# Two graph layers and two expert layers in one kernel: the order of the first graph layer, of its routing, of the beta add and of the early filter pieces is changed

## Chip, cores and metric

One Trainium2 chip, one core. The metric is device microseconds of one execution; the lower the better. All times of the trace are in microseconds (us) from the start of the span unless marked ns.

## What is computed

The input is x, 2048 x 128, and a dense 2048 x 2048 matrix adj with few entries that are not zero. Four layers follow each other, each with a residual:

```python
x = x + elu((A_hat @ layernorm(x)) @ w)              # A = adj + I, A_hat = A * deg^-1/2 on both sides
x = x + moe0(layernorm(x))                           # 16 experts, top 2, relu, biases, then layernorm * gamma + beta
x = x + relu(new_adj @ (h2 @ W_gcn) + b_gcn)         # new_adj: tanh(adj*adj) where adj > 0, 350 largest of a row
x = x + moe1(layernorm(x))                           # 16 experts, top 2, silu(h1) * h2, no biases
```

In the third line h2 is tanh(layernorm(x) @ W_proj + b_proj). In the expert layers each row of x goes to two of 16 experts, and the two results are added with softmax weights. All arithmetic is in float32, and the whole of adj, turned, stays in the tile `adjT` (16 tiles of 128 x 2048) from the load on; the filter tanh(relu(a)^2) of the third line is written over it in place.

## The kernel before

Every engine has its own hand-written program, and semaphores tie them together. So the order of the work is the order of the code.

**Load (L339 to L367, L592 to L602, L807 to L834, L1150 to L1184).** Rows of adj come in 16 blocks of 128 x 2048 through a ring of four (`nat`). For each block t TensorE turns 16 squares of 128 x 128 into four banks, q = 0 to 3 (L1160). VectorE copies the banks of q = 0, 1 into `adjT` (L820) and counts the entries above zero (L816, `nnz`); ScalarE sums the rows (L595, `deg`) and copies the banks of q = 2, 3 (L599). On VectorE a block is: count, two copies. VectorE also takes the statistics of x for each group of four blocks (L788, L791), and GpSimd makes the scales of the rows from these and from `deg` (L553 to L565); VectorE then writes the scaled tokens of the group into `xagg` (L803, `scaled_tokens`), from the second group's first block on.

**Products of the first graph layer.** The output is four groups g of 512 columns, one bank each; a group needs 16 products of 128 x 512, one for each token tile j (L1147). Products whose blocks are there run beside the turning of the next group of blocks: 4, 12 and 20 of them, so 36 of 64 during the load. A call `all_in(g)` first waits for the copies and the scaled tokens of a whole group. Behind the load come the turning of the expert biases b1 (L1323, L834) and then `graph_layer_end(0, ...)` with the 28 other products in order of groups. The last product of a group has the group's own rows ahead of it (L1239, A = adj + I). A list says after how many products which later step of which group comes: `to_token_major` (times w, L1195), `turn_tokens` (L1203), `gate_logits` (L1209), `count_ranks` (L1217, L1220).

**From a group to its routing.** When a group is complete, ScalarE copies its bank out (L610), TensorE multiplies by w, ScalarE makes the two parts of the elu (L625, L626), VectorE adds them to `xres` (L848, L851), takes the layer norm (ends with `shift`, L902), ScalarE writes the normed tokens (`tokens_out`, L634), TensorE turns them, ScalarE copies them (L642), TensorE makes the gate logits, VectorE takes the two best of each token (`gate_group`) and, from counts that TensorE makes, the place of each row (`rank_group`, ends at L892). In `after_aggregation` VectorE runs one group's first half ahead of the second half of the group before it.

**From routing to the slots of layer 0.** As soon as a group's places are known, GpSimd scatters the group's rows into the DRAM buffer `dispatched`, eight indirect transfers a group, 32 in all (L484). When the last group is done, VectorE writes `run_end` (L951) in `runs_and_weights`, makes the weights of the rows there, then plans the slots (`plan_slots`, ends at L947 with `slots_known`) and squares the first eight filter pieces (L967, 1024 columns each). ScalarE waits for `slots_known`, loads registers and then takes the Tanh of these pieces (L659). SyncE fills the 128 rows behind each of the 16 runs (L377) as soon as `run_end` is there, and then waits:

```python
                sp.wait_ge(slots_known[l], 1)
                fl = sp.value_load(flag[0:1, 0:1], min_val=0, max_val=N) if l == 0 else None
                more.append(is_beyond(sp))
                sp.wait_ge(filled[l], 16 * E)
                sp.wait_ge(scattered[l], 16 * K * NT)
```

**The slot loop.** 42 slots of 128 rows follow. For each, SyncE loads the rows (L387) and the expert's first weights (L392), TensorE turns them (L1291) and multiplies (L1282), ScalarE adds the bias and takes the relu (L673), TensorE multiplies again (L1270), VectorE adds the second bias (L1012), GpSimd returns the rows by an indirect transfer (L498). In between, 37 slots each square one piece of 432 columns on VectorE and take its Tanh on ScalarE. GpSimd adds beta to `xres` (L571) between its scatter and its first return.

**Behind the loop.** VectorE squares eight late pieces of 1074 columns (L967), SyncE loads the returned rows (L426) when the returns have landed, and VectorE adds them (`combine`, L978) group by group; the second graph layer follows. Layer 1 of the experts runs through the same functions.

## Time and profile before

| what | value |
|---|---|
| median of 3 runs | 470.48 us (467.67 to 472.01) |
| profiled execution | 468.63 us, its span 466.9 us |
| mean granted TensorE clock | 0.834 of full |
| busy: TensorE, VectorE, ScalarE, GpSimd | 311.7, 281.2, 186.9, 190.7 us |

Of the profiled execution 1.7 us lie outside the span. PE is TensorE, PEld its weight loads, DVE is VectorE, ACT ScalarE, POOL GpSimd, SP SyncE; a q behind an engine's name marks the queue that issues transfers. L12 is line 12 of the kernel before. A row of the timeline has start, duration, engine, line, operation, tiles (written <- read), and in brackets the idle time of its engine just before it and what ended it. Rows that follow each other are merged, with their count behind an x. A TensorE product in float32 shows as two records.

### The profile page before, as it was taken

What the parts mean: (1) busy time and instruction counts of PE and PEld (TensorE: products, weight loads), DVE (VectorE), ACT (ScalarE), POOL (GpSimd) and SP (SyncE); (2) the same over time, 40 slices, a digit from 0 to 9 for tenths busy, and PEclk for the clock granted to TensorE, in tenths of its full rate; (3) what the DMA queues carried; (4) which work ended last, traced back from release to release, by engine and by line L of the source; (5) the groups of instructions that cost most, each with busy time, mean ns of one, the idle gap of its engine ahead of it and who ended that gap; (6) DMA issues with size and microseconds to landing.
All of it is one profiled execution on the core that took longest, in us unless ns stands there. A gap on an engine that the chain in (4) does not pass through costs nothing. (4 is left out here: it accounts for less than half of the span.)

```text
span 466.9 us, 6965 instructions
## 1 busy us (share of the span) xinstructions
PE 311.7 (67%) x1687; PEld 225.4 (48%) x1688; DVE 281.2 (60%) x1028; ACT 186.9 (40%) x401; POOL 190.7 (41%) x229
## 2 busy tenths in 40 slices
PE   3657999999850009888820499999941069999910
PEld 2545555465440008777720245454531069999910
DVE  1999786237778905877868980006877424544417
ACT  3669374246240515778753312213230114444400
POOL 2022020100677983766761431000477706656630
PEclk9989799999965556999975579999965559999975
DMA  8777450260113214666515037000082737777635
GB/s 296 305 331 276 174 182 0 71 200 1 41 46 97 63 53 136 191 186 180 156 29 180 0 121 240 0 0 1 25 231 75 209 98 248 241 255 232 202 101 184
DMA packets 50712, 66.06 MB, mean 141 GB/s; under 512 B 7332, under 2 KB 38465, under 8 KB 48496
## 3 DMA queue, kind: packets, MB, share of 16 engines
q1 hardware_dynamic: 39888, 46.12, 31.5%
q10 hardware_dynamic: 6048, 11.01, 6.5%
q0 software_dynamic: 4736, 8.47, 5.6%
q8 instruction: 15, 0.25, 0.2%
q14 instruction: 25, 0.20, 0.2%
HBM read 42.93 MB, written 12.94 MB: 120 GB/s over the span
## 5 line engine op out<-in xcount | busy, mean ns | idle before, releaser
L1147 PE MATMUL bank<-adjT,xagg 128*128 128x512 f32 x256 | 124.4, 615 | 1.9 <-DVE xagg L803 1.6
L484 POOL DMA_INDIRECT dispatched<-xmoe,pos x64 | 72.6, 1135 | 101.9 <-DVE pos L892 83.6
L498 POOL DMA_INDIRECT expert_out<-slot_out,early x84 | 85.2, 1014 | 58.9 <-ACT slot_out L734 21.8
L1147 PEld LDWEIGHTS bank<-adjT,xagg 128*128 128x128 f32 x256 | 46.2, 198 | 39.8 <-issue 39.4
L1291 PE MATMUL bank<-ident,slot_in 128*128 128x128 f32 x84 | 25.3, 301 | 56.6 <-DMA slot_in<-dispatched 56.4
L1160 PE MATMUL bank<-ident,region 128*128 128x128 f32 x256 | 39.7, 304 | 19.8 <-DVE adjT L820 12.8
L1160 PEld LDWEIGHTS bank<-ident,region 128*128 128x128 f32 x256 | 34.6, 159 | 37.4 <-issue 35.4
L659 ACT ACTIVATE adjT<-adjT 128x432 f32<-128x432 f32 (+2 forms) x53 | 37.8, 718 | 27.1 <-DVE adjT L967 25.0
L1282 PE MATMUL bank<-slotT,adjT 128*128 128x128 f32 x336 | 46.5, 283 | 0.1
L1282 PEld LDWEIGHTS bank<-slotT,adjT 128*128 128x128 f32 x336 | 42.9, 200 | 0.3 <-issue 0.3
L1291 PEld LDWEIGHTS bank<-ident,slot_in 128*128 128x128 f32 x84 | 12.5, 149 | 59.7 <-DMA slot_in<-dispatched 59.2
L1005 DVE COPY slotT<-bank 128x128 f32<-128x128 f32 x84 | 24.1, 287 | 28.5 <-PE bank L1291 27.4
L967 DVE SCALAR_TENSOR_TENSOR adjT<-adjT 128x432 f32<-128x432 f32 (+2 forms) x53 | 41.1, 795 | 0.0
L1118 DVE TENSOR_TENSOR hbuf<-adjT,bank 128x256 f32<-128x256 f32 x42 | 17.7, 421 | 35.5 <-ACT adjT L740 35.5
L816 DVE TENSOR_SCALAR_CACHE_REDUCE hbuf<-region 128x2048 bf16<-128x2048 f32 x16 | 36.5, 2281 | 0.4
L1270 PE MATMUL bank<-region,hbuf 128*128 x168 | 29.4, 300 | 6.8 <-ACT hbuf L673 5.5
L673 ACT ACTIVATE hbuf<-bank,b1T 128x128 f32<-128x128 f32 x84 | 25.7, 359 | 19.2 <-PE bank L1282 16.9
L595 ACT ACTIVATE wide<-region 128x2048 bf16<-128x2048 f32 x16 | 30.7, 1916 | 2.5 <-DMA region<-in_adj_dram 2.5
L599 ACT COPY adjT<-bank 128x512 f32 x32 | 18.0, 587 | 27.9 <-PE bank L1160 27.9
L1270 PE MATMUL bank<-adjT,hbuf 128*128 x168 | 26.9, 284 | 2.2 <-issue 2.2
L820 DVE COPY adjT<-bank 128x512 f32<-128x512 f32 x32 | 21.1, 688 | 12.1 <-PE bank L1160 12.1
L1270 PEld LDWEIGHTS bank<-region,hbuf 128*128 128x128 f32 x168 | 22.8, 197 | 10.9 <-issue 9.7
(158 smaller groups left out, 446.1 us busy)
## 6 DMA issues: line engine op xcount, KB each, us to landing
region<-in_adj_dram SPq DMA_DIRECT2D x16, 1024.0 KB, 5.0
adjT<-region ACTq DMA_DIRECT2D x42, 256.0 KB
slot_in<-dispatched SPq DMA_DIRECT2D x84, 65.0 KB, 2.1
region<-in_L_ffn_w_dram SPq DMA_DIRECT2D x42, 128.0 KB
region<-in_L_ffn_w_dram SPq DMA_DIRECT2D x2, 2048.0 KB, 11.2
dispatched<-fill_rows SPq DMA_DIRECT2D x32, 65.0 KB, 3.3
region<-expert_out SPq DMA_DIRECT2D x4, 512.0 KB, 5.6
adjT<-expert_out SPq DMA_DIRECT2D x4, 512.0 KB, 5.6
```

What stands on the lines that cost most here:

```text
L484: G.indirect_dma_start(out=dispatched, out_offset=bass.IndirectOffsetOnAxis(ap=pos[:, k, t:t + 1], axis=0), in_=xmoe[:, t, :], in_offset=N ...
L498: G.indirect_dma_start(out=expert_out, out_offset=bass.IndirectOffsetOnAxis(ap=early[:, s:s + 1], axis=0), in_=slot_out[:, h, :], in_offse ...
L595: nc.scalar.activation(junkA, nat[:, r, :], ACT.Copy, accum_out=deg[:, bass.ds(i * RING + r, 1)]).then_inc(deg_ready, 1)
L659: nc.scalar.activation(a, a, ACT.Tanh).then_inc(filtered, 1)
L673: last = nc.scalar.activation(hidT[:, b, f * P:(f + 1) * P], bank[2 + b][:, f * P:(f + 1) * P], ACT.Relu, bias=b1T[:, f, bass.ds(expert_of ...
L816: V.tensor_scalar(junkV, nat[:, r, :], 0.0, 0.0, ALU.is_gt, ALU.add, accum_out=nnz[:, t:t + 1]).then_inc(nnz_ready, 1)
L967: V.scalar_tensor_tensor(out=a, in0=a, scalar=0.0, in1=a, op0=ALU.max, op1=ALU.mult).then_inc(squared, 1)
L1147: return [lambda j=j: T.matmul(bank[g][:], xagg[:, j, :], adjT[:, j, g * GW:(g + 1) * GW], start=(j == first), stop=(j == last)) for j in ...
L1160: last = T.transpose(bank[4 + q][:, b * P:(b + 1) * P], nat[:, r, (q * GT + b) * P:(q * GT + b + 1) * P], ident[:])
L1270: last = T.matmul(bank[6 + b][:, 0:D], hidT[:, b, f * P:(f + 1) * P], w_down[:, bass.ds(expert_of(s - DOWN), 1), f, :], start=(f == 0), st ...
L1282: last = T.matmul(bank[2 + b][:, f * P:(f + 1) * P], up_w[l][:, h, f * P:(f + 1) * P], slotT[:, b, :], start=True, stop=True)
L1291: T.transpose(bank[s % 2][:, 0:P], slot_in[:, h, 0:D], ident[:]).then_inc(row_turned[l], 1)
```

## The change

- **Load.** The loops over blocks are written out. Block 1 of adj is asked for ahead of x. On VectorE a block is now: two copies, the scaled tokens of the group before (in a group's first block), the count; the x statistics of a group stand behind its second block.
- **Products.** From block 5 on one product follows each of q = 1, 2, 3; the list of products that may run grows at blocks 5, 9 and 13. A group's own rows follow its first product. Thirty of the 64 products run up to the end of the load, five of them behind the last turning; 34 follow in order of groups. The biases b1 are turned behind block 8 into the fourth group's bank.
- **Routing of layer 0.** Group 2 is routed (both halves) ahead of the first half of group 3, on VectorE and ScalarE, and its turn, logits and counts stand in TensorE's list ahead of the last step.
- **Slot plan.** `run_end` first, then `plan_slots`, then the row weights, in both layers.
- **Filter pieces.** Six early pieces of 1024 columns (before eight), all on ScalarE: Relu, Square, Tanh in place, each waiting for the one before. They start behind the Exp of the gaps and all groups' products, ahead of ScalarE's wait for `slots_known`. Loop pieces have 416 columns (before 432), late pieces 1404 (before 1074).
- **Beta.** The add moves from GpSimd, between scatter and returns, to VectorE, between the late squares and `combine`.

```diff
-    EARLY_PIECES, LATE_PIECES = 8, 8
+    EARLY_PIECES, LATE_PIECES = 6, 8
...
-    EARLY_PIECE = NT * N // (4 * EARLY_PIECES)
-    LOOP_PIECE = NT * N // (2 * LOOP_PIECES) // 16 * 16
+    EARLY_PIECE = N // 2
+    LOOP_PIECE = NT * N // (2 * LOOP_PIECES) // 32 * 32
...
-            pool.wait_ge(xn_ready[0], NG)
-            for g in range(NG):
-                xg = xres[:, g * GT:(g + 1) * GT, :]
-                steps.inc(G.tensor_tensor(xg, xg, beta[:, :].unsqueeze(1).to_broadcast([P, GT, D]), ALU.add))
-            steps.wait()
             return_rows(0)
...
             def first_pieces():
                 for k in range(EARLY_PIECES):
-                    filter_piece(k, piece(k))
+                    a = piece(k)
+                    for n, f in enumerate((ACT.Relu, ACT.Square)):
+                        nc.scalar.activation(a, a, f).then_inc(early_filter, 1)
+                        act.wait_ge(early_filter, 2 * k + n + 1)
+                    nc.scalar.activation(a, a, ACT.Tanh).then_inc(filtered, 1)
...
+            act.wait_ge(agg_done[0], NG)
+            first_pieces()
             act.wait_ge(slots_known[0], 1)
             fl = act.value_load(flag[0:1, 0:1], min_val=0, max_val=N)
             act.wait_ge(b1_ready, 1)
             more.append(is_beyond(act))
-            first_pieces()
...
             steps.inc(V.tensor_copy(flag[0:1, 0:1], bank[3][0:1, 400:401]))
-            runs_and_weights(0)
-
+            runs_known_to_sync(0)
             plan_slots(0)
-            for k in range(EARLY_PIECES):
-                square_piece(piece(k))
+            row_weights(0)
...
             for g in range(NG):
+                xg = xres[:, g * GT:(g + 1) * GT, :]
+                steps.inc(V.tensor_tensor(xg, xg, beta[:, :].unsqueeze(1).to_broadcast([P, GT, D]), ALU.add))
+            steps.wait()
+            for g in range(NG):
                 combine(0, g, xagg)
...
+            def product0(g, j):
+                if g == NG - 1 and j == 0:
+                    pe.wait_ge(b1_ready, 1)
+                last = T.matmul(bank[g][:], xagg[:, j, :], adjT[:, j, g * GW:(g + 1) * GW],
+                                start=(j == 0), stop=(j == NT - 1))
+                if j == 0:
+                    own_rows(g)
+                if j == NT - 1:
+                    last.then_inc(agg_done[0], 1)
...
             graph_layer_end(0, [
-                (6, to_token_major, 0), (10, to_token_major, 1), (16, turn_tokens, 0), (17, gate_logits, 0),
-                (17, to_token_major, 2), (20, count_ranks, 0), (21, turn_tokens, 1), (22, gate_logits, 1)])
+                (7, to_token_major, 0), (11, to_token_major, 1), (17, turn_tokens, 0), (19, gate_logits, 0),
+                (21, to_token_major, 2), (22, count_ranks, 0), (25, turn_tokens, 1), (26, gate_logits, 1),
+                (30, count_ranks, 1), (31, turn_tokens, 2), (32, gate_logits, 2), (34, count_ranks, 2)])
```

VectorE in the load, at blocks 8 and 9 of adj. Before, the count of a block (L816) stands ahead of its copies (L820), and the scaled tokens of group 1 (L803) behind those of block 8:

```order
L788 BN_STATS stats<-xres 128x6 x4
L791 BN_AGGR mv<-stats 128x2 x4
L816 TENSOR_SCALAR hbuf,nnz<-region 128x2048
L820 COPY adjT<-bank 128x4x128 x2
L803 TENSOR_SCALAR xagg<-xres,rstd,shift 128x128 x4
L816 TENSOR_SCALAR hbuf,nnz<-region 128x2048
```

Now (L819 is the copies, L808 the scaled tokens, L824 the count, L793 and L796 the x statistics):

```order
L819 COPY adjT<-bank 128x4x128 x2
L808 TENSOR_SCALAR xagg<-xres,rstd,shift 128x128 x4
L824 TENSOR_SCALAR hbuf,nnz<-region 128x2048
L819 COPY adjT<-bank 128x4x128 x2
L824 TENSOR_SCALAR hbuf,nnz<-region 128x2048
L793 BN_STATS stats<-xres 128x6 x4
L796 BN_AGGR mv<-stats 128x2 x4
```

The scaled tokens moved ahead of block 8's count, and group 2's statistics behind block 9.

TensorE at the end of the first graph layer. Before, from its sixth-last product on (L1147; L1239 is a group's own rows), with group 2 turned (L1203) and its logits (L1209) behind the last product:

```order
L1147 MATMUL bank<-adjT,xagg 128x512 x5
L1239 MATMUL bank<-ident,xagg 128x128 x4
L1147 MATMUL bank<-adjT,xagg 128x512
L1195 MATMUL bank<-gnn_w,wide 128x128 x4
L1217 MATMUL bank<-scratch,not_before 128x128
L1220 MATMUL bank<-scratch,ones 128x128
L1203 MATMUL bank<-ident,xmoe 128x128 x4
L1209 MATMUL bank<-gate_w,slot_in 128x16 x4
L1217 MATMUL bank<-scratch,not_before 128x128
L1220 MATMUL bank<-scratch,ones 128x128
L1203 MATMUL bank<-ident,xmoe 128x128 x4
L1209 MATMUL bank<-gate_w,slot_out 128x16 x4
```

Now (L1176 is a product, L1233 the product with w, L1241 the turn, L1247 the logits, L1255 and L1258 the counts):

```order
L1176 MATMUL bank<-adjT,xagg 128x512
L1241 MATMUL bank<-ident,xmoe 128x128 x4
L1176 MATMUL bank<-adjT,xagg 128x512
L1247 MATMUL bank<-gate_w,slot_in 128x16 x4
L1176 MATMUL bank<-adjT,xagg 128x512 x2
L1255 MATMUL bank<-scratch,not_before 128x128
L1258 MATMUL bank<-scratch,ones 128x128
L1233 MATMUL bank<-gnn_w,wide 128x128 x4
L1241 MATMUL bank<-ident,xmoe 128x128 x4
L1247 MATMUL bank<-gate_w,slot_out 128x16 x4
```

Group 2's turn and logits moved between the last four products, and its counts stand ahead of group 3's product with w.

ScalarE between the Exp of the gaps (L654) and the slot loop. Before, with the register loads of `flag` and `beyond` ahead of the pieces (L659):

```order
L654 ACTIVATE gap<-gap 128x16
L681 TENSOR_LOAD flag
L681 ISA x2
L325 TENSOR_LOAD beyond
L325 ISA x2
L659 ACTIVATE adjT<-adjT 128x1024 x8
L306 TENSOR_LOAD slot_expert
```

Now, from the last two of the six pieces on (L666 is Relu and Square, L668 Tanh):

```order
L666 ACTIVATE adjT<-adjT 128x1024 x2
L668 ACTIVATE adjT<-adjT 128x1024
L666 ACTIVATE adjT<-adjT 128x1024 x2
L668 ACTIVATE adjT<-adjT 128x1024
L687 TENSOR_LOAD flag
L687 ISA x2
L328 TENSOR_LOAD beyond
L328 ISA x2
L309 TENSOR_LOAD slot_expert
```

All three register loads now stand behind the pieces; no row that loads a function table stands among them.

## Rows read from the trace of the kernel before

**Rows 1.** Windows: busy us of PE, PEld, DVE, ACT, POOL; clock; DMA share, GB/s.
```profile
25.00:50.00 25.00, 18.06 (x99) 13.08 (x98) 24.56 (x48) 18.93 (x24) 5.18 (x13) 0.85 0.76 294
50.00:75.00 25.00, 24.01 (x108) 14.24 (x108) 19.14 (x31) 14.67 (x20) 3.17 (x7) 0.95 0.35 127
```

**Rows 2.** Timeline, from the last group's routing to the first slots.
```profile
142.22 0.22 ACT L654 ACTIVATE gap<-gap 128x16 f32<-128x16 f32 x1 [4.07 <-DVE gap L873]
...
144.59 0.15 DVE L951 CAST run_end<-base 1x16 int32<-1x16 f32 x1
...
146.36 8.90 SPq L377 DMA_DIRECT2D dispatched<-fill_rows  x16
...
154.37 0.17 DVE L947 CAST slot_expert<-se_f 1x47 int32<-1x47 f32 x1
154.47 9.15 DVE L967 SCALAR_TENSOR_TENSOR adjT<-adjT 128x1024 f32<-128x1024 f32 x8
...
156.19 8.52 ACT L659 ACTIVATE adjT<-adjT 128x1024 f32<-128x1024 f32 x8 [13.75 <-DVE adjT L967]
...
171.61 0.36 SPq L387 DMA_DIRECT2D slot_in<-dispatched  x1
...
173.42 0.48 PE L1291 MATMUL bank<-ident,slot_in 128*128 128x128 f32 x1 [30.84 <-DMA slot_in<-dispatched]
...
177.19 1.14 ACT L673 ACTIVATE hbuf<-bank,b1T 128x128 f32<-128x128 f32 x4 [12.49 <-PE bank L1282]
```

**Rows 3.** Timeline of POOL: scatter's first issue, its 28th, its last, and beta.
```profile
117.80 1.40 POOL L484 DMA_INDIRECT dispatched<-xmoe,pos  x1 [31.70 <-DVE pos L892]
...
154.48 9.98 POOL L484 DMA_INDIRECT dispatched<-xmoe,pos  x1 [0.30 <-issue]
...
168.55 0.95 POOL L484 DMA_INDIRECT dispatched<-xmoe,pos  x1 [0.30 <-issue]
169.52 4.92 POOL L571 TENSOR_TENSOR xres<-xres,beta 128x512 f32<-128x512 f32 x4
```

**Rows 4.** Timeline of PE: two waits for scaled tokens, and the last product.
```profile
47.19 2.05 PE L1147 MATMUL bank<-adjT,xagg 128*128 128x512 f32 x2 [0.65 <-DVE xagg L803]
...
68.42 1.10 PE L1147 MATMUL bank<-adjT,xagg 128*128 128x512 f32 x2 [0.99 <-DVE xagg L803]
...
124.09 1.02 PE L1147 MATMUL bank<-adjT,xagg 128*128 128x512 f32 x2
```

**Rows 5.** Groups by line over the span: busy us, mean ns, idle before.
```profile
L816 DVE TENSOR_SCALAR_CACHE_REDUCE hbuf<-region 128x2048 bf16<-128x2048 f32 x16 | 36.5, 2281 | 0.4
L595 ACT ACTIVATE wide<-region 128x2048 bf16<-128x2048 f32 x16 | 30.7, 1916 | 2.5 <-DMA region<-in_adj_dram 2.5
L788 DVE BATCH_NORM_STATS2 stats<-xres 128x6 f32<-128x128 f32 x64 | 13.9, 281 | 10.4 <-DMA xres<-in_x_dram 10.0
L851 DVE SCALAR_TENSOR_TENSOR xres<-hbuf,xres 128x512 f32<-128x512 f32 x4 | 2.8, 692 | 0.1
```

**Rows 6.** Timeline of layer 1, from its slot plan to its first slots.
```profile
367.21 0.17 DVE L947 CAST slot_expert<-se_f 1x47 int32<-1x47 f32 x1
...
368.71 2.57 ACTq L725 DMA_DIRECT2D adjT<-region  x4
...
375.51 1.94 SPq L387 DMA_DIRECT2D slot_in<-dispatched  x4
```

**Rows 7.** DMA issues: tiles, queue, count, KB each, median us to landing.
```profile
dispatched<-fill_rows SPq DMA_DIRECT2D x32, 65.0 KB, 3.3
dispatched<-xmoe,pos POOLq DMA_INDIRECT x64, 2.4
```

**Rows 8.** Timeline behind the slot loop: late pieces, last return, first tokens.
```profile
238.34 9.59 DVE L967 SCALAR_TENSOR_TENSOR adjT<-adjT 128x1074 f32<-128x1074 f32 x8
...
240.76 2.07 POOL L498 DMA_INDIRECT expert_out<-slot_out,early  x1 [0.30 <-issue]
...
248.64 1.14 DVE L978 SCALAR_TENSOR_TENSOR xagg<-region,wrow,xmoe 128x128 f32<-128x128 f32 x4 [0.71 <-DMA region<-expert_out]
```

More of the change, by code:

```diff
@@ L1172, in all_in, with own_rows @@
[L1172 to L1184 removed]
+            def own_rows(g):
+                for b in range(GT):
+                    T.matmul(bank[g][:, b * P:(b + 1) * P], xagg[:, g * GT + b, :], ident[:], start=False, stop=False)
@@ new lines, in turn_rows @@
+            def turn_rows(t, q):
+                r = t % RING
+                if q == 0:
+                    pe.wait_ge(nat_in[r], (t // RING + 1) * 16)
+                if t >= 1:
+                    pe.wait_ge(adjT_dve if q < 2 else adjT_act, 2 * (t - 1) + q % 2 + 1)
+                for b in range(GT):
+                    last = T.transpose(bank[4 + q][:, b * P:(b + 1) * P],
+                                       nat[:, r, (q * GT + b) * P:(q * GT + b + 1) * P], ident[:])
+                last.then_inc(adj_turned, 1)
@@ L1185, in _ @@
+            for _ in range(FIRST_LEFT):
+                product0(*todo0.pop(0))
             all_in(NG - 1)
+            for i in range(NG):
+                todo0 += [(i, j) for j in range(0 if i == NG - 1 else (NG - 1) * GT, NT)]
+            todo0.sort()
             def to_token_major(l, g):
```

208 lines of the change are left out of this document (105 added, 103 removed).

## Prediction

> **What bounds the kernel now.** I read the busy times by window first [rows 1]. From 25 to 50 us VectorE is busy 24.56 of 25 us and TensorE only 18.06: VectorE paces the start of the load. From 50 to 75 TensorE has 24.01 of 25: it is the bound there. Then I looked for the longest hole in TensorE, in the timeline of the first layer's routing [rows 2]: before its first slot transpose at 173.42 it sat idle for 30.84 us, waiting for the first row block of `dispatched`, whose load SyncE issued at 171.61. That issue waits for three things in `slots(0)`: the plan of the slots, 16 fill transfers, and the 32 row scatters that GpSimd issues. The plan was there at 154.54 (154.37 + 0.17), the fills were issued by 155.26 (146.36 + 8.90). The scatter was last: one issue takes 0.95 and 0.30 lie between two, 1.26 a step, but the 28th shows 9.98 us instead of 0.95 [rows 3]. It began at 154.48, 0.01 us after VectorE began eight square pieces, and ended 0.84 us after they did (154.47 + 9.15 = 163.62) [rows 2, 3]. ScalarE's eight Tanh pieces began only at 156.19 and still ran to 164.71. So I read the hold as VectorE's: 9.0 us on the path that sets the end.
>
> **The change, part by part.** The sum is made against the profiled execution: span 466.9, time 468.63 us; the median of the runs is 470.48.
>
> *Load and groups: -4.0 at the end of routing.* Before, the first products of group 1 start at 47.19, held by VectorE's scaled tokens (L803), and from there TensorE hardly stops until its last product at 124.09 [rows 4]. Now the scaling of block 8 stands ahead of that block's count, not behind it: 2.3 earlier (a count is 2.28 [rows 5]). The x statistics of group 2 are behind it too, some 1.1 us of work (4 x 0.281 [rows 5]); VectorE also starts without waiting for x, but blocks 2 to 4 of adj arrive as before, so of the 1.1 I keep 0.6. The wait of 0.99 at 68.42 goes, since block 12 is reordered alike. Against that, group 2's turn and logits and two counts now stand ahead of the last product, while group 0's own rows and the turn of the biases go into idle time: +0.4 net. In the tail behind the last product TensorE no longer puts group 2's count ahead of group 3's turn: -0.4. 2.3 + 0.6 + 1.0 - 0.4 + 0.4 is 3.9, taken as 4.0, so `run_end` moves from 144.59 to 140.6. The bounds are 0 (VectorE's new order waits for TensorE elsewhere) and -6 (the whole 1.1 kept and the extra steps fall into waits).
>
> *Plan ahead of the row weights: nothing by itself.* The plan comes 2.2 us earlier, but it was never last: it ended 17 us before the first slot load here [rows 2]. In layer 1 it ended at 367.38 (367.21 + 0.17) and the first slot load was issued at 375.51 [rows 6]; the scatter covers it. Were the scatter gone, 2.2 would show.
>
> *Early pieces on ScalarE alone.* VectorE no longer squares before the loop, so the 28th scatter is not held. The scatter also starts earlier: group 0 is no longer finished behind six products that now come after it, so I put its start at 110 instead of 117.80; 31 steps of 1.26 and about 1 us of small delays bring the last issue to 150, and with 2.4 to landing and 0.66 for SyncE's register loads (171.61 less 168.55 less 2.4) the scatter would allow the first slot load at 153.1 [rows 2, 3, 7]. What is late next is the fill: 140.6 + 1.77 (146.36 less 144.59) + 8.90 less one issue of 0.56, + 3.3 to landing + 0.66 = 154.7. That is 16.9 us before 171.61.
>
> The cover for ScalarE's work is thin. Six pieces take 18 passes over 1024 columns, and Relu and Square on this shape are not in the trace. The nearest row is Tanh on the same piece, 8.52 / 8 = 1.065 [rows 2]; from below, ScalarE's copy of 2048 columns (1.916, [rows 5]) gives 0.96 per pass, so 17.2 in all; from above I allow 0.3 more for each of 12 passes that now wait for their own end: 22.8. I take 1.065 and 0.1 per wait, 20.4. They start behind the Exp of the gaps (142.44 less 4.0 = 138.4) and end at 158.8. Behind them are queued ScalarE's register loads, now not ahead of the pieces: the trace shows 1.33 for two of three (368.71 less 367.38 [rows 6]), so 2.0. ScalarE is ready at 160.8. The first hidden layer of the loop asks for it 5.58 after the first slot load (177.19 less 171.61): 160.3. So +0.5 (bounds 0 and +2.9); TensorE, and through the ring every engine of the loop, waits for it.
>
> *Loop.* 37 square pieces shrink by 16 columns, 0.02 us each. I take 0; bound -0.6.
>
> *Behind the loop: +5.0.* The eight late pieces grow from 1074 to 1404 columns. 1024 columns take 1.144 and 1074 take 1.199, so 0.0011 per column and 1.56 per piece: 12.5 instead of 9.59, +2.9 [rows 2, 8]. Then VectorE adds beta, four times 128x512: the nearest row is L851 (same shape, 0.692), so 2.8; GpSimd's 4.92 for the same add is the upper bound [rows 3, 5]. There it cost nothing: it ended at 174.44, ahead of the first hidden layer of the loop and so of any return. On VectorE it is queued ahead of `combine`. The cover is the 0.71 that VectorE waited for tokens at 248.64 [rows 8]. 2.9 + 2.8 - 0.7 = 5.0, and everything behind follows.
>
> Sum: -16.9 + 0.5 + 5.0 = -11.4, or 457.2 on this execution. It lies 1.85 under the median, one of three runs; I add half of that and say 458.0.
>
> A rule of the Trainium skill bears on the hold. Its page "SBUF — State Buffer", section "Who interferes with whom", says that a VectorE instruction with two SBUF inputs contends with a GpSimd instruction that reads SBUF, by an exclusive lock held for one whole instruction, the loser blocking fully. The last return issue under the late pieces fits it: 2.07, which is 0.95 and one piece of 1.2 [rows 3, 8]. The early issue does not: 9.98 is eight pieces long, not one. By the rule 1.1 of the 9.0 would be VectorE's and 7.9 would stay; the scatter would then allow 161.0 and the sum would be -5.1; by the row it is -11.4. The row decides; what the rule leaves is rival (4).
>
> **Rivals.** (1) *The front gains nothing*: TensorE's end part, with 34 products left instead of 28, waits for logits and counts at each new step, and routing ends where it did. For it: at 140 us the chain is one of waits, not of work. Against it: TensorE had almost no idle time that the change adds to. Then the fill allows 158.7, and the sum is -7.4: 462.1.
> (2) *The late train holds the last returns*: GpSimd's last two return issues are held for all eight late pieces, as the early issue was, not for one piece. They then end at about 238.34 + 12.5 + 2.2 = 253.1 instead of 242.83 (240.76 + 2.07); tokens come 5.8 later (248.64 less 242.83), at 258.9, against 253.6 for VectorE: +5.3, 463.3. For it: 9.98. Against it: 2.07 under a train of the same kind.
> (3) *ScalarE held GpSimd* (slower than before): if the issue was held by the Tanh passes, 20.4 us of passes now hold more. At 138.4 some ten issues are left; held to 158.8, the last starts at 170.2 and the first slot load comes at 173.3, 1.7 late; with +5.0 behind the loop that is 475.3 + 0.9 = 476.2. It decides from a hold of about 13 us on: 1.6 of slack to the fill and the 11.4 of the sum. For it: the issue ended 0.25 before ScalarE's last pass. Against it: it was held from 154.48 on, ScalarE began at 156.19. The same page of the Trainium skill, by its section "SBUF: two separate sides", gives ScalarE ports of its own; that would leave (3) out.
> (4) *Another holder*: 7.9 of the 9.0 is neither VectorE's nor ScalarE's and meets the scatter again. For it: the hold is longer than any one piece. Against it: it begins and ends with VectorE's train. The scatter allows 153.1 + 7.9 = 161.0, 6.3 behind the fill: -5.1, 464.4.
>
> **How the numbers follow.** Forecast 0.58, with its own range 454 to 462.5 (front -6, ScalarE 0, loop -0.6 at one end; ScalarE +2.9 and beta's further 2.1 at the other). (1) 0.16, (2) 0.13, (3) 0.06, (4) 0.05, and 0.02 for the rest. The range 452 to 466 takes in (1), (2) and (4) and leaves out (3). A measurement of this kernel can tell about 1% from no change, 4.7 us. Faster by over 1% (under 465.8): the forecast, (1), (2) and (4), 0.92, less their tails, 0.06: 0.86; within 1%: those tails and the rest, 0.08; slower by over 1%: (3), 0.06.
>
> **What the profile after would show.** Right: no scatter issue over 2 us; first slot load near 154.7, right behind the last fill's landing; the first group-1 products near 44; ScalarE's 18 passes ending within 2 us of the first hidden layer; VectorE busy without a gap from the last slot to `combine`, which starts some 15 us after the last slot's result. Wrong: a long issue beside ScalarE's passes (3), returns held for several us behind the loop (2), `run_end` at 144 (1), or a loop of other length, which I have taken as unchanged (171.61 to 238.34).

## The result, and the profile after

The changed kernel takes 455.88 us (median of 10 runs, 454.37 to 461.62); the kernel before took 468.16 (10 runs, those of the table above among them, 465.51 to 472.01). The ratio is 0.9745, with a 95% interval of 0.9702 to 0.9787: faster, by some 12 us. Ratios here and below leave out slow executions, over 1.5% above the fastest of their kernel, which medians and ranges keep (461.62 here; below, one each of `after_again`, 462.86, `beta_pool`, 461.29, `squares_back`, 1136.65, and the kernel before, 562.35). The profiled execution after has a span of 454.1 and a time of 455.9 us; before it was 466.9 and 468.63.

The windows that answer to [rows 1] (columns as there):

```profile
25.00:50.00 25.00, 21.31 (x126) 15.81 (x125) 24.63 (x47) 18.74 (x27) 3.17 (x7) 0.94 0.76 288
50.00:75.00 25.00, 25.00 (x134) 16.38 (x133) 24.40 (x44) 16.22 (x22) 6.33 (x14) 1.00 0.35 127
```

TensorE does more in both windows (21.31 for 18.06 us, 25.00 for 24.01), and the granted clock, the first of the last three columns, is 0.94 and 1.00 where it was 0.85 and 0.95. The lower clock is not gone from the load: from 15 to 20 and from 25 to 30 us it is 0.72 and 0.69, where the kernel before has 1.00 in both. These stretches lie ahead of group 1, and TensorE still waits for VectorE's copies behind them (1.32 us before 38.12).

PE's timeline, which answers to [rows 4]: the first products of group 1, the last products, and the last matmuls with `gnn_w`.

```profile
41.64 0.63 PE L1197 MATMUL bank<-ident,region 128*128 128x128 f32 x4 [1.26 <-DVE adjT L819]
43.38 0.63 PE L1197 MATMUL bank<-ident,region 128*128 128x128 f32 x4 [1.11 <-DVE xagg L808]
43.84 1.02 PE L1176 MATMUL bank<-adjT,xagg 128*128 128x512 f32 x2
...
115.83 1.96 PE L1176 MATMUL bank<-adjT,xagg 128*128 128x512 f32 x4
...
118.46 1.16 PE L1233 MATMUL bank<-gnn_w,wide 128*128 128x128 f32 x8
```

Group 1 starts 3.35 earlier (43.84 for 47.19), and its first two products take 1.02 us, not the 2.05 of [rows 4]. That 2.05 was TensorE at half clock (1.2 of 2.4 GHz): two such products take 1.10 at 68.42.

The routing's end and the start of the slots, answering to [rows 2], by engine, in four pieces: DVE, ACT, SP and PE.

```profile
137.04 0.15 DVE L963 CAST run_end<-base 1x16 int32<-1x16 f32 x1
...
144.87 0.17 DVE L960 CAST slot_expert<-se_f 1x47 int32<-1x47 f32 x1
```

```profile
134.87 2.13 ACT L666 ACTIVATE adjT<-adjT 128x1024 f32<-128x1024 f32 x2
137.03 1.06 ACT L668 ACTIVATE adjT<-adjT 128x1024 f32<-128x1024 f32 x1
...
157.42 1.31 ACT L677 ACTIVATE hbuf<-bank,b1T 128x128 f32<-128x128 f32 x4 [3.73 <-PE bank L1317]
```

```profile
138.67 8.59 SPq L379 DMA_DIRECT2D dispatched<-fill_rows  x16
...
151.84 0.38 SPq L389 DMA_DIRECT2D slot_in<-dispatched  x1
```

```profile
153.76 0.48 PE L1326 MATMUL bank<-ident,slot_in 128*128 128x128 f32 x1 [18.70 <-DMA slot_in<-dispatched]
```

`run_end` comes at 137.04 (before 144.59) and the first slot load at 151.84 (before 171.61). TensorE's hole ahead of the first slot is 18.70 us, not 30.84. ScalarE's first hidden layer waits 3.73 us for TensorE: ScalarE, with its passes over the early pieces behind it, is not late.

POOL's timeline, answering to [rows 3]: the first scatter issue, the last one, and the first return.

```profile
105.73 1.40 POOL L486 DMA_INDIRECT dispatched<-xmoe,pos  x1 [31.75 <-DVE pos L897]
...
146.53 0.96 POOL L486 DMA_INDIRECT dispatched<-xmoe,pos  x1 [0.31 <-issue]
161.97 1.00 POOL L500 DMA_INDIRECT expert_out<-slot_out,early  x1 [14.48 <-DVE early L1020]
```

No scatter issue takes over 1.5 us, though nine of them lie beside ScalarE's passes from 134.87 on. The scatter starts 12.1 earlier and ends 22.0 earlier (146.53 for 168.55). What SyncE waits for there is its waits' answer, us in total, times, longest:

```profile
SPq L401 <- DMA dispatched<-xmoe,pos: 2.6, 1, 2.6
```

L401 is the wait for the scatter; it stands behind the wait for the fills. So the scatter's landing is the last thing before the first slot load, but the last fill, issued at 146.9, lands within about half a microsecond of it. From 136 us on the scatter's median landing is this (DMA issues: count, median us):

```profile
dispatched<-xmoe,pos POOLq DMA_INDIRECT x9, 3.9
```

Over both layers of the kernel before it was 2.4 [rows 7], but there too the landings were longer beside the fills: 2.3 for the issues from 130 to 146 us, 4.3 for those from 148 to 152. In the kernel after the last issue took 4.5. The last fills took 3.8, as the last of layer 0 did before (from 152 to 156); the 3.3 of [rows 7] is the median over both layers.

Behind the loop, answering to [rows 8] (DVE, then POOL):

```profile
221.00 12.34 DVE L982 SCALAR_TENSOR_TENSOR adjT<-adjT 128x1404 f32<-128x1404 f32 x8
233.25 2.50 DVE L1109 TENSOR_TENSOR xres<-xres,beta 128x512 f32<-128x512 f32 x4
235.79 1.14 DVE L993 SCALAR_TENSOR_TENSOR xagg<-region,wrow,xmoe 128x128 f32<-128x128 f32 x4
```

```profile
221.56 1.92 POOL L500 DMA_INDIRECT expert_out<-slot_out,early  x1 [0.71 <-DVE slot_out L1025]
223.78 1.23 POOL L500 DMA_INDIRECT expert_out<-slot_out,early  x1 [0.30 <-issue]
```

VectorE runs without a gap from its late squares through beta into `combine`, 14.79 us after the squares' start (10.30 before). The last returns are let go after 1.92 and 1.23 us.

The account against the terms of the prediction, us, each from the lines above and from [rows 2] and [rows 8]:

| stretch | predicted | measured | from |
|---|---|---|---|
| first slot load | -16.9 | -19.8 | 171.61 to 151.84 |
| ScalarE late at the loop | +0.5 | 0 | first hidden layer 5.58 after the load, as before |
| slot loop | 0 | +2.4 | 66.73 to 69.16, load to late squares |
| late pieces and beta | +5.0 | +4.5 | 10.30 to 14.79 |
| from `combine` to the end | 0 | 0 | 218.3 in both |
| span | -11.4 | -12.8 | 466.9 to 454.1 |

### The profile page after: what moved, and what is told of

Read it like the earlier page. It is cut to its first block and busy times, and to the rows that moved or that the text cites. A ratio compares the mean times of both kernels' runs of the same rounds, so it can differ in the third digit from the quotient of the medians.

```text
span 454.1 us, 6819 instructions
## 1 busy us (share of the span) xinstructions
PE 305.7 (67%) x1687; PEld 223.4 (49%) x1688; DVE 277.2 (61%) x1024; ACT 195.3 (43%) x408; POOL 175.8 (39%) x225
## 5 line engine op out<-in xcount | busy, mean ns | idle before, releaser
L500 POOL DMA_INDIRECT expert_out<-slot_out,early x84 | 84.2, 1002 | 69.8 <-DVE early L1020 28.2
L486 POOL DMA_INDIRECT dispatched<-xmoe,pos x64 | 63.4, 990 | 100.9 <-DVE pos L897 82.6
L1176 PE MATMUL bank<-adjT,xagg 128*128 128x512 f32 x128 | 61.5, 597 | 0.0
L1165 PE MATMUL bank<-adjT,xagg 128*128 128x512 f32 x128 | 59.0, 605 | 0.0
L659 ACT ACTIVATE adjT<-adjT 128x416 f32<-128x416 f32 (+1 forms) x45 | 31.3, 696 | 16.6 <-DVE adjT L982 16.4
L824 DVE TENSOR_SCALAR_CACHE_REDUCE hbuf<-region 128x2048 bf16<-128x2048 f32 x16 | 36.4, 2277 | 0.0
L1165 PEld LDWEIGHTS bank<-adjT,xagg 128*128 128x128 f32 x128 | 23.9, 195 | 25.2 <-issue 25.2
L982 DVE SCALAR_TENSOR_TENSOR adjT<-adjT 128x416 f32<-128x416 f32 (+1 forms) x45 | 34.1, 770 | 0.0
L745 ACT ACTIVATE adjT<-bank 128x256 f32<-128x256 f32 x42 | 16.2, 385 | 28.7 <-PE bank L1317 27.5
```

The lines of the kernel that those rows point to most:

```text
L486: G.indirect_dma_start(out=dispatched, out_offset=bass.IndirectOffsetOnAxis(ap=pos[:, k, t:t + 1], axis=0), in_=xmoe[:, t, :], in_offset=N ...
L500: G.indirect_dma_start(out=expert_out, out_offset=bass.IndirectOffsetOnAxis(ap=early[:, s:s + 1], axis=0), in_=slot_out[:, h, :], in_offse ...
L659: nc.scalar.activation(a, a, ACT.Tanh).then_inc(filtered, 1)
L824: V.tensor_scalar(junkV, nat[:, r, :], 0.0, 0.0, ALU.is_gt, ALU.add, accum_out=nnz[:, t:t + 1]).then_inc(nnz_ready, 1)
L982: V.scalar_tensor_tensor(out=a, in0=a, scalar=0.0, in1=a, op0=ALU.max, op1=ALU.mult).then_inc(squared, 1)
L1165: return [lambda j=j: T.matmul(bank[g][:], xagg[:, j, :], adjT[:, j, g * GW:(g + 1) * GW], start=(j == first), stop=(j == last)) for j in ...
```

## Experiments

**What holds the scatter: the front alone, and ScalarE's part alone.** `front_alone` is the kernel after with the old piece sizes, the squares on VectorE behind the plan, the weights ahead of the plan and beta on GpSimd; `scalar_alone` is the kernel before with only ScalarE's part and the piece sizes of after.

The edits of `front_alone`, against the kernel after:

```diff
-    EARLY_PIECES, LATE_PIECES = 6, 8
+    EARLY_PIECES, LATE_PIECES = 8, 8
...
+            row_weights(0)
             plan_slots(0)
-            row_weights(0)
+            for k in range(EARLY_PIECES):
+                square_piece(piece(k))
```

Those of `scalar_alone`, against the kernel before:

```diff
-                    filter_piece(k, piece(k))
+                    a = piece(k)
+                    for n, f in enumerate((ACT.Relu, ACT.Square)):
+                        nc.scalar.activation(a, a, f).then_inc(early_filter, 1)
+                        act.wait_ge(early_filter, 2 * k + n + 1)
+                    nc.scalar.activation(a, a, ACT.Tanh).then_inc(filtered, 1)
...
-            for k in range(EARLY_PIECES):
-                square_piece(piece(k))
```

> The kernel after with its other parts undone: beta on GpSimd, eight early pieces squared on VectorE behind the plan, row weights ahead of the plan. Theory (VectorE's square train holds a scatter issue that falls beside it, and the fill is last otherwise): run_end stays near 137.0 as after; the plan then ends near 147.0, within 0.5 us of the last scatter issue (146.53 after), so at most the last issue meets the train. If it misses it, no issue is over 2 us, the first slot load is near 151.8 as after, and with nothing added behind the loop the span is 466.9 - 19.8 = 447, ahead of the kernel after; if it meets it, the last issue takes 9 to 10 us and the first slot load comes at 158 to 159, span near 454. Rival (the ScalarE part is what lets the scatter go, whatever the train meets): some issue in the middle of the scatter is held for 9 us and the span is 455 or more. Rival (the front's gain was only 4.0): run_end 140.6.

> The kernel before with the early pieces on ScalarE alone and the piece sizes of after; load, groups, plan order and beta as before. Theory (the 9.0 us were VectorE's square train): run_end 144.6, no scatter issue over 2 us, the last issue near 159.5, first slot load near 162.6 (scatter's landing, the fill would allow 158.7), late pieces +2.9: span 466.9 - 9.0 + 2.9 = 460.8, time near 462.5, ratio 0.987. Rival (another holder): the issue near 154.5 still takes 8 to 10 us, first slot load 171, time 471. Rival (ScalarE's passes hold GpSimd): issues of more than 9 us between 142.5 and 162, time over 475.

Measured, beside the kernel before (467.54 us): `front_alone` 459.57 us, ratio 0.98 (0.9739 to 0.9862); `scalar_alone` 463.98 us, ratio 0.9892 (0.9839 to 0.9945). POOL and DVE of `front_alone`:

```profile
146.90 9.98 POOL L485 DMA_INDIRECT dispatched<-xmoe,pos  x1 [0.30 <-issue]
156.90 4.91 POOL L572 TENSOR_TENSOR xres<-xres,beta 128x512 f32<-128x512 f32 x4
```

```profile
137.01 0.15 DVE L962 CAST run_end<-base 1x16 int32<-1x16 f32 x1
...
146.89 9.15 DVE L981 SCALAR_TENSOR_TENSOR adjT<-adjT 128x1024 f32<-128x1024 f32 x8
```

The train met the very last issue (behind it GpSimd goes on to beta) and held it for the same 9.98 us as the 28th issue in [rows 3]; the first slot load came at 158.98, 12.6 earlier than before and 7.1 later than in the kernel after. So the hold goes with the train, not with a place in the scatter. The span, expected near 454, came to 457.8: the loop took 67.85, and what lies behind `combine` 220.7 for 218.3. In `scalar_alone` there is no train, and no issue was over 1.4 us; the last one ended at 159.6 and the first slot load came at 161.76, 9.9 earlier than before, where 9.0 was expected. Its late squares cost 2.0 and its loop was long (70.36), as was what lies behind `combine` (220.2 for 218.3), so the span gained only 2.3 in that profile. Each part is worth something alone, and their sum at the first slot load (12.6 + 9.9) is more than the two together (19.8): in the kernel after it is the landings, no longer the hold, that bound that load. From the end of the last issue to the load it takes 4.35 us there, and 2.1 and 2.2 in the two others.

**Which of VectorE's trains hold.** Five kernels put work of VectorE back beside the last scatter issues: `squares_back` its six squares behind the plan; `squares_gapped` the same, each waiting for ScalarE's Tanh of the piece before; `squares_bounds` the same as `squares_back`, with the scatter issued with a limit, as the returns are; `relu_on_vector` only the max with 0, ScalarE doing Square and Tanh; `relu_accum` that max in the form that also sums what it writes.

On VectorE, in `squares_back` and `squares_bounds`:

```diff
             plan_slots(0)
+            for k in range(EARLY_PIECES):
+                square_piece(piece(k))
             row_weights(0)
```

In `squares_gapped`, at the same place:

```diff
+            for k in range(EARLY_PIECES):
+                dve.wait_ge(filtered, k)
+                square_piece(piece(k))
```

On GpSimd, in `squares_bounds`:

```diff
-                                in_=xmoe[:, t, :], in_offset=None).then_inc(scattered[l], 16)
+                                in_=xmoe[:, t, :], in_offset=None, bounds_check=run_last,
+                                oob_is_err=False).then_inc(scattered[l], 16)
```

In the loop behind the plan, `relu_on_vector` and then `relu_accum`:

```diff
+                V.tensor_scalar(piece(k), piece(k), 0.0, None, ALU.max).then_inc(early_relu, 1)
```

```diff
+                V.tensor_scalar(piece(k), piece(k), 0.0, 0.0, ALU.max, ALU.add,
+                                accum_out=early_sum[:, k:k + 1]).then_inc(early_relu, 1)
```

> The kernel after with its six early pieces squared on VectorE right behind the plan, ScalarE doing Tanh alone. Theory (VectorE's train holds the issue beside it for its whole length): the train runs from 145.0 to 151.9, one of the last two scatter issues takes 7 to 8 us, the first slot load is near 156.2 in place of 151.84, +4.4: time 460. Rival (the rule of one instruction): the issue takes 2.1 and the next one 2.1, the last fill stays last, first slot load 151.8, time 456. The late pieces are as after in both.

> The kernel after with the first pass of its six early pieces (max with 0, one input from SBUF) on VectorE behind the plan, Square and Tanh on ScalarE. If only instructions with two inputs from SBUF hold GpSimd: no scatter issue over 2 us, first slot load 151.8, but ScalarE's 12 passes start near 146 and end near 159, so the loop starts some 3 us late. If any train of VectorE over SBUF holds it: one of the last two issues takes as long as the train (4 to 7 us) and the first slot load comes at 154 to 156.

> The kernel with the squares back on VectorE, each now waiting for ScalarE's Tanh of the piece before, so that gaps of about 1.1 lie between them. If the hold lasts as long as VectorE leaves no gap, the issue is let go behind the first piece and takes about 2 us; the next one takes 1 to 2. First slot load near 152. If it lasts as long as pieces are queued, the issue takes over 10 us.

> The kernel with the squares back on VectorE, and the scatter issued with a limit on the row numbers, as the returns are. If the returns escape the late train after one piece because of the form of their DMA, the issue beside the early train now takes about 2 us in place of 7.4 and the first slot load comes at 152 to 153. If the form does not matter, it takes 7.4 again and the load comes at 157.

> The kernel with the first pass of the early pieces on VectorE, now in the form that also sums what it writes (one input, one element a cycle: 1.1 a piece by the count's 2.28 for 2048 columns, in place of 0.61). If what holds GpSimd is an instruction with two inputs or one that runs at twice the rate, no issue is over 2 us here. If any train of VectorE holds it, one issue takes 6 to 7.4. In either case ScalarE's passes end late, near 160, and the loop begins some 2 to 3 us late.

The train on DVE and the issue beside it on POOL, of `squares_back`:

```profile
146.03 6.88 DVE L978 SCALAR_TENSOR_TENSOR adjT<-adjT 128x1024 f32<-128x1024 f32 x6
```

```profile
146.34 7.43 POOL L486 DMA_INDIRECT dispatched<-xmoe,pos  x1 [0.31 <-DVE slot_expert L956]
```

of `relu_on_vector`:

```profile
145.70 3.68 DVE L1014 TENSOR_SCALAR adjT<-adjT 128x1024 f32<-128x1024 f32 x6
```

```profile
146.01 4.23 POOL L487 DMA_INDIRECT dispatched<-xmoe,pos  x1 [0.30 <-DVE slot_expert L961]
```

of `relu_accum` (the first two of its pieces; the two issues lie beside the first three):

```profile
144.71 1.20 DVE L1015 TENSOR_SCALAR_CACHE_REDUCE adjT<-adjT 128x1024 f32<-128x1024 f32 x1
145.85 0.07 DVE L1015 DVE_READ_ACCUMULATOR adjT<-adjT 128x1 f32 x1
145.85 1.20 DVE L1015 TENSOR_SCALAR_CACHE_REDUCE adjT<-adjT 128x1024 f32<-128x1024 f32 x1
```

```profile
145.02 0.96 POOL L488 DMA_INDIRECT dispatched<-xmoe,pos  x1 [0.31 <-DVE slot_expert L962]
146.28 0.96 POOL L488 DMA_INDIRECT dispatched<-xmoe,pos  x1 [0.31 <-issue]
```

of `squares_gapped`:

```profile
145.39 1.21 DVE L978 SCALAR_TENSOR_TENSOR adjT<-adjT 128x1024 f32<-128x1024 f32 x1
147.78 1.23 DVE L978 SCALAR_TENSOR_TENSOR adjT<-adjT 128x1024 f32<-128x1024 f32 x1 [1.18 <-ACT adjT L659]
```

```profile
145.69 1.74 POOL L486 DMA_INDIRECT dispatched<-xmoe,pos  x1 [0.30 <-DVE slot_expert L956]
147.74 0.96 POOL L486 DMA_INDIRECT dispatched<-xmoe,pos  x1 [0.30 <-issue]
```

and the issue of `squares_bounds`, beside a train of 6.88 that began at 146.90:

```profile
147.20 7.45 POOL L488 DMA_INDIRECT dispatched<-xmoe,pos  x1 [0.30 <-DVE slot_expert L959]
```

| train | its length | the issue beside it | first slot load |
|---|---|---|---|
| 8 squares, two inputs (before, `front_alone`, and `tokens_first` below) | 9.15 | 9.98, 9.98, 9.68 | 171.61, 158.98, 166.99 |
| 6 squares (`squares_back`) | 6.88 | 7.43 | 157.13 |
| 6 squares, limit on the rows (`squares_bounds`) | 6.88 | 7.45 | 158.03 |
| 6 max, one input, 0.61 each (`relu_on_vector`) | 3.68 | 4.23 | 153.60 |
| 6 max with sum, one input, 1.14 each (`relu_accum`) | 6.9 | 0.96, 0.96 | 151.43 |
| 6 squares with gaps of 1.1 (`squares_gapped`) | 1.21 a piece | 1.74, 0.96 | 152.13 |

The hold is as long as the train, to within 0.9 us, for squares with two inputs and for the max at 0.61 a piece. The max with the sum, gapless and longer, holds nothing; it takes 1.14 a piece of 1024 columns where the plain max takes 0.61. The short reading of the sum between its pieces is not what lets GpSimd in: the first issue runs from 145.02 to 145.98, almost all of it within the first piece. A train with gaps holds an issue for its own piece only; one issue shows it, as the second begins 0.04 ahead of the next piece. So it is not any work of VectorE, and it is not the number of pieces queued: beside the scatter it is a gapless train of the form with two inputs, or of the max at double rate. The Trainium skill sorts them so: its page "SBUF — State Buffer", section "Who interferes with whom", says that an instruction of VectorE with at most one SBUF input and outside the 2-port modes does not contend with GpSimd, that one in a 2-port mode does, and that one with two inputs does where GpSimd reads SBUF. The runs agree with each of the three (0.96, 4.23, 7.43), if the plain max, at 0.61 where the other form takes 1.14, is taken for one in such a mode, and the issue, whose row has `xmoe` and `pos` as read, for one that reads SBUF. By the same section the lock lasts one whole instruction; the gapped train agrees (1.74), and the gapless ones, held through six and eight pieces, do not.

The first slot loads came as expected but for 0.4 to 1.0: 157.13 in `squares_back` (156.2), 153.60 in `relu_on_vector` (154 to 156). With that later load ScalarE was only 0.6 late in `relu_on_vector`; in `relu_accum` it was 2.3 late, as expected. In `squares_gapped`, where squares and Tanh wait for each other, it was 6.8 late (first hidden layer 12.33 behind the load for 5.58). The form of the DMA does not matter (7.45). `squares_back` took 459.64 us in its profiled execution (expected 460), ratio 0.9817 (0.9726 to 0.9908); one run each of the others gave 456.11 (`relu_on_vector`), 458.14 (`relu_accum`), 461.11 (`squares_gapped`) and 462.1 (`squares_bounds`).

Why the late squares let the returns go after one piece (1.92 and 1.23 above; 2.07 in [rows 8]) stays open. Those trains are gapless and have two inputs too, and there a hold ends with a piece: the third piece of [rows 8] ends at 241.94 (238.34 and three of 1.20), the issue begun at 240.76 ends 0.9 later. The limit on the row numbers, the difference in the issue that was tried, is not the reason.

**Where the front's gain came from.** `tokens_first` is the kernel before with one step of VectorE's order moved.

```diff
-                    V.tensor_scalar(junkV, nat[:, r, :], 0.0, 0.0, ALU.is_gt, ALU.add,
-                                    accum_out=nnz[:, t:t + 1]).then_inc(nnz_ready, 1)
+                    turned = g >= 1 and r == 0
+                    if not turned:
+                        V.tensor_scalar(junkV, nat[:, r, :], 0.0, 0.0, ALU.is_gt, ALU.add,
+                                        accum_out=nnz[:, t:t + 1]).then_inc(nnz_ready, 1)
...
-                    if g >= 1 and r == 0:
+                    if turned:
                         scaled_tokens(g - 1)
+                        V.tensor_scalar(junkV, nat[:, r, :], 0.0, 0.0, ALU.is_gt, ALU.add,
+                                        accum_out=nnz[:, t:t + 1]).then_inc(nnz_ready, 1)
```

> The kernel before with one step of VectorE's order changed: in blocks 4, 8 and 12 of the load it copies the turned rows and scales the tokens first, and counts the block behind that. By the prediction's terms: first products of group 1 at 44.9 in place of 47.19 (one count, 2.3), the wait of 0.99 at 68.42 gone, run_end 144.59 - 3.3 = 141.3. If TensorE's half clock between 47 and 53 (2.3 us lost there) came of its pause before those products, it goes too and run_end comes at 139.0, clock 0.93 or more from 25 to 50 us in place of 0.85. If the missing 3.5 of the front are the order of the products instead, run_end stays at 141.3. The scatter is held as before if the train still meets it: time 462 to 465.

Measured: 465.71 us (10 runs), ratio 0.9929 (0.9898 to 0.9961), `run_end` at 140.92. PE of `tokens_first`, and its window from 25 to 50:

```profile
44.08 0.63 PE L1164 MATMUL bank<-ident,region 128*128 128x128 f32 x4 [0.54 <-DVE adjT L822]
45.70 1.10 PE L1151 MATMUL bank<-adjT,xagg 128*128 128x512 f32 x2 [0.99 <-DVE xagg L803]
...
49.23 0.60 PE L1164 MATMUL bank<-ident,region 128*128 128x128 f32 x4
...
64.44 1.10 PE L1151 MATMUL bank<-adjT,xagg 128*128 128x512 f32 x2 [0.85 <-DVE xagg L803]
...
121.81 1.16 PE L1199 MATMUL bank<-gnn_w,wide 128*128 128x128 f32 x8 [0.68 <-ACT wide L610]
```

```profile
25.00:50.00 25.00, 19.61 (x111) 14.23 (x112) 24.11 (x46) 19.85 (x26) 5.01 (x12) 0.93 0.75 281
```

Group 1 starts only 1.5 earlier (45.70), not 2.3, and the wait ahead of group 2 stays (0.85 for 0.99). But the products run at full clock from the first (1.10 for two), and from there to the matmuls with `gnn_w` of group 3 it takes 76.11 (45.70 to 121.81) where before took 78.60 (47.19 to 125.79). The products' order is the same in both. The first three products and the two turnings among them take 3.53 (45.70 to 49.23) in place of 6.15 (47.19 to 53.34): 2.62 for the half clock. The shorter wait at 64.44 gives 0.14, and from 49.23 to that wait it takes 0.27 more than before. The rows of the kernel before that these stand against:

```profile
45.56 0.98 PE L1160 MATMUL bank<-ident,region 128*128 128x128 f32 x4 [2.43 <-DVE adjT L820]
...
53.34 0.60 PE L1160 MATMUL bank<-ident,region 128*128 128x128 f32 x4
...
125.79 1.16 PE L1195 MATMUL bank<-gnn_w,wide 128*128 128x128 f32 x8 [0.68 <-ACT wide L610]
```

Neither branch of the expectation was met as written: 140.92 lies near the first (141.3), but by other terms, and the clock came back as in the second. Before the clock fell, TensorE had stood 2.43 us for VectorE's copies of block 8 and 0.65 for the tokens; here it stood 0.54 and 0.99, and in the kernel after 1.26 and 1.11. What of these the clock answers to was not tried. `run_end` moved by 3.67 here, of the 7.55 in the kernel after; the other 3.9 belong to the rest of its new order, which was not taken apart.

**The plan's place, beta, and a version ahead of both.**

`weights_first`, on VectorE:

```diff
             runs_known_to_sync(0)
-            plan_slots(0)
             row_weights(0)
+            plan_slots(0)
```

`beta_pool`, on GpSimd between the scatter and the returns (VectorE's loop goes):

```diff
             send_tokens(0)
 
+            pool.wait_ge(xn_ready[0], NG)
+            for g in range(NG):
+                xg = xres[:, g * GT:(g + 1) * GT, :]
+                steps.inc(G.tensor_tensor(xg, xg, beta[:, :].unsqueeze(1).to_broadcast([P, GT, D]), ALU.add))
+            steps.wait()
             return_rows(0)
```

`beta_pool_late_scalar` has this too; its last two late pieces go from VectorE to ScalarE:

```diff
+            for k in range(PIECES - 2, PIECES):
+                a = piece(k)
+                for f in (ACT.Relu, ACT.Square):
+                    nc.scalar.activation(a, a, f).then_inc(early_filter, 1)
+                    later[0] += 1
+                    act.wait_ge(early_filter, later[0])
+                nc.scalar.activation(a, a, ACT.Tanh).then_inc(filtered, 1)
```

> The kernel after once more, for the runs of this call and for a second profile of its slot loop. In the profile of after the loop (first slot load to the start of the late squares) took 69.16, before 66.73; the four kernels profiled since, whose loops differ only by pieces of 416 or 432 columns, took 67.86, 67.85, 68.33 and 70.36. If the 2.4 is the change's, the loop takes 69 again; if it varies from run to run, it can take anything from 66.5 to 70.5, and the first slot load stays within 1 us of 151.8.

> The kernel after with the row weights ahead of the slot plan in the first layer, as before. Theory (the plan is never last): the plan ends near 147.1 in place of 145.0, the first slot load stays at 151.8 within 1 us, time as after within what can be told. Rival (the plan's place is worth its 2.2 us): first slot load 154.

> The kernel after with beta added on GpSimd again, between its last scatter issue and its first return. Theory (beta on VectorE is on the path behind the loop, and GpSimd's 4.9 are covered): from the start of the late squares to the combine 12.3 in place of 14.8, -2.5; time 453.4. Rival (the tokens are last then): they land some 9.8 behind the start of the late squares, which is ahead of 12.3, so no. Rival (GpSimd's 4.9 are not covered): its first return is held beyond 162 and the loop grows by what beta overlaps.

> The kernel after with beta on GpSimd and the last two of the eight late pieces on ScalarE alone (Relu, Square, Tanh), as its early ones are. VectorE's train is 6 x 1.54 = 9.3 and the tokens land 9.8 behind its start, so the combine starts near 9.8 in place of 14.8: -5.0, time 451. ScalarE ends 1.7 + 6 x 1.53 + 6 x 1.37 = 19 behind the start of the train, before its next work, which comes 5 earlier too (25 less 5 = 20). If ScalarE is late there, the gain is nearer 4.

The four ran together, beside the kernel before (468.42 us):

| kernel | median, us | ratio to before (95%) | late squares to `combine` |
|---|---|---|---|
| `after_again` | 458.49 | 0.9837 (0.9748 to 0.9925) | 14.78 |
| `weights_first` | 459.46 | 0.9824 (0.9758 to 0.9891) | 14.79 |
| `beta_pool` | 457.39 | 0.9755 (0.9685 to 0.9826) | 12.26 |
| `beta_pool_late_scalar` | 453.21 | 0.9692 (0.9626 to 0.9759) | 9.87 |

`weights_first`: the plan ends 9.95 behind `run_end` (137.92 to 147.87), 2.0 later than after, and the first slot load comes 15.58 behind `run_end`, against 15.01 in `after_again` (137.36 to 152.37); the ratio is the same. The plan's place is worth nothing here that can be told.

`beta_pool`: the combine comes 12.26 behind the late squares' start (226.86 to 239.12), 2.5 less, as expected. Its profiled execution has its front some 4 us later than kernels with the same front, so only this stretch is read from it; in the time the 2.5 is not to be told from noise.

`beta_pool_late_scalar`, DVE and then ACT:

```profile
221.75 9.28 DVE L995 SCALAR_TENSOR_TENSOR adjT<-adjT 128x1404 f32<-128x1404 f32 x6
231.62 1.14 DVE L1006 SCALAR_TENSOR_TENSOR xagg<-region,wrow,xmoe 128x128 f32<-128x128 f32 x4 [0.59 <-DMA region<-expert_out]
```

```profile
239.21 1.37 ACT L718 ACTIVATE adjT<-adjT 128x1404 f32<-128x1404 f32 x1
241.63 1.65 ACT L728 ACTIVATE xagg<-xres,shift,rstd 128x128 f32<-128x128 f32 x4 [1.05 <-POOL shift L549]
```

The combine now waits 0.59 for the tokens, as it did for 0.71 in [rows 8], and starts 9.87 behind the squares (expected 9.8). ScalarE ends its two pieces at 240.58 and still waits 1.05 for its next work. What lies behind `combine` took 219.7 in this profile and 218.1 in that of `after_again`. The median is 5.3 under that of `after_again` and 15.2 under that of before. The stretch of 4.9 is shown by the trace; of the whole, the interval still overlaps that of `after_again` by 0.1 points.

`after_again` answers the loop: 67.13 (152.37 to 219.50) for the same kernel that took 69.16. Kernels with the loop of before took 66.73, 67.85 (`front_alone`) and 69.20 (`tokens_first`, 166.99 to 236.19). So the 2.4 by which the loop grew in the profile of after lies within what it varies from profile to profile, and is not shown to be the change's.

## Why the prediction was right, and where it was not

*The hold.* Right in its cause: VectorE's squares held the scatter. `scalar_alone` takes the train away and the hold goes; `front_alone` and `squares_back` move the train, and the hold moves with it and has its length. ScalarE's passes hold nothing, so rival (3) falls, and nothing of the 9.0 is left in the kernel after, so rival (4) falls. Its -5.1 should have been -5.6: a load at 161.0 would have covered the +0.5 of ScalarE.

*Load and groups, -4.0.* This is the step that failed, in size: `run_end` moved by 7.55, beyond the bound of -6. Group 1 started 3.35 earlier (2.9 was given for it). From there to the last group's matmuls with `gnn_w` it took 74.62 in place of 78.60, 3.98 less, where only the wait of 1.0 was counted, and 0.4 on either side. The window of this stretch, before and after (columns of [rows 1]):

```profile
47.19:125.79 78.60, 76.46 (x312) 43.59 (x312) 48.11 (x157) 34.47 (x67) 11.26 (x18) 0.97 0.28 96
43.84:118.46 74.62, 73.60 (x316) 42.23 (x314) 54.52 (x193) 34.97 (x69) 16.33 (x24) 1.00 0.34 114
```

Of the 3.98, 2.86 is busy time of TensorE (76.46 to 73.60), and by `tokens_first` 2.6 of it is the half clock, for which the sum had no term; the rows that showed it were in hand: two products in 2.05 at 47.19 and in 1.10 at 68.42 [rows 4], and 0.85 in the column of the clock [rows 1]. The other 1.1 is idle time (2.14 to 1.02): the waits for tokens (0.99), for ScalarE (0.68) and for the biases (0.28) went, and some 0.8 of others came. The tail behind it gave 0.2. Rival (1) falls.

*The first slot load, 154.7, right behind the last fill.* It came at 151.84. The 3.55 that `run_end` came ahead of 140.6 would have made 151.1; the landings took 0.7 of it back: 4.5 for the last scatter issue and 3.8 for the last fills, where the sum had 2.4 and 3.3, medians over both layers. The same lengths stood in the trace before (4.3 and 3.8). Fills and scatter came within half a microsecond, and the profile puts the wait down to the scatter, so "the fill becomes last" was wrong in the name though nearly right in the time. The scatter started at 105.73, not 110, and its last issue came at 146.53, not 150.

*Plan ahead of the row weights, nothing.* Right (`weights_first`).

*ScalarE, +0.5.* It cost 0. Its 18 passes ended at 153.70 after 18.8 us, not 20.4: Relu and Square take 1.065 each as Tanh does, and the 12 waits for their own end cost next to nothing. Its slack at the first hidden layer was 3.73 before its register loads are counted.

*Loop, 0.* Measured +2.4, and 67.13 in the second profile; not the change's, as far as shown.

*Behind the loop, +5.0.* Measured +4.5: the late squares 12.34 less 9.59 is +2.75 (given as 2.9), beta 2.50 (given as 2.8), the cover of 0.71 gone as said. `beta_pool` shows that beta's 2.5 lies on the path, `beta_pool_late_scalar` that the rest of the +4.5 does. Rival (2) falls: the returns were held for 0.9 and 0.25 us, not for a train.

The errors in the front (3.55 too little) and in the loop (2.4 not counted) went against each other, and the sum was off by 1.4 of span; that it came so near is in part luck.

## What to carry to other kernels

Where a GpSimd DMA issue lies on the path, look at what VectorE does beside it: a gapless train of two-input or double-rate instructions held one issue for its whole length here, and moving the train to ScalarE, spacing it, or using a one-input form at single rate freed it; the last two made ScalarE late (6.8 and 2.3 us). When a wait goes, look at the clock's column in its window as well: here the half clock cost 2.6 us behind waits of 2.43 and 0.65, though what brought it was not tried. Where a transfer's landing is a term of the sum, take it from issues that had the same company: the median over the span (2.4) hid the 4.3 beside the fills. And add to an engine that is gapless up to the next stage's start only what another engine cannot take: here moving beta and two late pieces elsewhere shortened that stretch by 4.9 us.

## What the runs showed of the hardware that was not expected

- One issue of 0.95 us took 4.23, 7.43, 7.45 and 9.98 us beside gapless trains of 3.68, 6.88, 6.88 and 9.15, and 1.74 beside the same squares with gaps. Beside the late trains, gapless and of the same form, an issue took 1.2 to 2.1 in every kernel. Which difference decides is open.
- The max over 1024 columns takes 0.61 us plain and 1.14 with the sum; only the first holds GpSimd.
- The scatter's landings took 2.3 us without fills beside them and 4.3 with them in the kernel before, and 3.9 with them in the kernel after.
- The slot loop took from 66.7 to 70.4 us in kernels whose loops hardly differ, and 67.13 and 69.16 in two profiles of one kernel, and what lies behind `combine` from 217.4 to 220.7; so a gain of 2 us elsewhere is to be read from its own stretch of the trace.
